# First attention: the division by the softmax sums moved from each tile of weights to the outputs of a head

**Trace summary.** How to read it: one execution, slowest core, us unless ns; L and a number is a source line. 1 busy time by engine, 2 the same in 40 slices (tenths; PEclk the granted TensorE clock), 3 DMA queues, 4 the chain that set the end, 5 groups by cost and what they waited for, 6 DMA issues and landing times. The chain is left out here.

```text
span 3136.5 us, 60190 instructions
## 1 busy us (share of the span) xinstructions
PE 2624.6 (84%) x23772; PEld 1550.9 (49%) x23772; DVE 2258.4 (72%) x5843; ACT 1509.2 (48%) x2444; POOL 846.7 (27%) x591
## 2 busy tenths in 40 slices
PE   0488997997998998899798899979997848988886
PEld 0144544554554554454454454546665634554554
DVE  4787887877877878778787788755665434688776
ACT  1565764765765766666576576424331012222221
POOL 1533343243333333433333324200000312111100
PEclk6699998998999999999999999989886888999998
DMA  3243144054055055044124314314001651021100
GB/s 93 78 115 78 44 133 102 8 156 115 2 149 129 2 135 142 2 124 113 42 78 122 79 38 133 75 55 169 28 21 57 229 174 47 15 74 41 41 7 20
DMA packets 154230, 256.00 MB, mean 82 GB/s; under 512 B 26687, under 2 KB 99032, under 8 KB 145368
## 3 DMA queue, kind: packets, MB, share of 16 engines
q1 hardware_dynamic: 150878, 243.77, 28.0%
q0 software_dynamic: 3072, 8.39, 0.8%
HBM read 156.34 MB, written 95.79 MB: 80 GB/s over the span
## 5 line engine op out<-in xcount | busy, mean ns | idle before, releaser
L894 ACT ACTIVATE eb<-bank,small 128x512 f32<-128x512 f32 x512 | 352.8, 689 | 557.7 <-DVE junk L947 555.0
L820 PE MATMUL bank<-kT,qbd 128*32 128x512 f16 x6144 | 432.6, 387 | 61.7 <-ACT eb L894 61.5
L947 DVE TENSOR_SCALAR_CACHE_REDUCE junk<-bank 128x512 f16<-128x512 f32 x512 | 350.7, 685 | 166.8 <-PE bank L820 152.5
L840 PE MATMUL bank<-feat,kron 128*128 128x512 f16 x1536 | 425.4, 387 | 0.0
L956 DVE SCALAR_TENSOR_TENSOR pb<-bank,eb 128x512 f32<-128x512 f32 x512 | 350.5, 685 | 11.2 <-issue 9.7
L852 PE MATMUL bank<-ident,pb 128*128 128x128 f32 x2048 | 320.1, 280 | 18.1 <-DVE pb L961 17.8
L961 DVE TENSOR_SCALAR pb<-pb,small 128x512 f32<-128x512 f32 x512 | 321.9, 629 | 18.0
L852 PEld LDWEIGHTS bank<-ident,pb 128*128 128x128 f32 x2048 | 256.9, 144 | 140.2 <-DVE pb L961 61.1
L906 ACT ACTIVATE ptT<-bank 128x512 f32<-128x512 f32 x512 | 305.1, 596 | 5.7 <-PE bank L852 5.4
L862 PE MATMUL bank<-ptT,vv 128*64 128x64 f32 x8192 | 277.9, 229 | 0.7 <-ACT ptT L906 0.7
L838 PE MATMUL bank<-sepB,sepA 128*128 128x512 f16 x512 | 202.0, 394 | 86.3 <-DVE pb L956 84.3
(11 more groups left out here) (294 smaller groups left out, 4353.4 us busy)
## 6 DMA issues: line engine op xcount, KB each, us to landing
feat_scratch<-stage SPq DMA_DIRECT2D x64, 1024.0 KB, 6.4
feat<-feat_scratch SPq DMA_DIRECT2D x64, 1024.0 KB, 10.7
stage<-in_boxT SPq DMA_DIRECT2D x32, 256.0 KB, 16.3
w1e<-in_w1T SPq DMA_DIRECT2D x8, 1024.0 KB, 6.5
w2e<-in_w SPq DMA_DIRECT2D x8, 1024.0 KB, 10.2
stage<-in_ctxT SPq DMA_DIRECT2D x8, 512.0 KB, 21.8
stage<-in_boxT SPq DMA_DIRECT2D x32, 128.0 KB, 14.4
xin<-in_x SPq DMA_DIRECT2D x8, 512.0 KB, 11.3
```

Of the source, the lines that this page charges most:

```text
L820: last = pe.matmul(Sb[t % 2][32 * i:32 * i + 32, :], qbd[:, g, x, i, j, :], kT[:, y, 4 * g + i, :], start=(x == y), stop=(x == 1))
L840: last = pe.matmul(G, kron[:, x, HT * g:HT * (g + 1), :].rearrange("p h i -> p (h i)"), feat[:, q % SLOTS, j, y, :], start=False, stop=(x ...
L894: act.activation(eb[:, t % 2, :], Sb[t % 2][:, :], ACT.Exp, bias=small[:, t % 2, 3:4], scale=LOWER).then_inc(s["exp"])
L947: dve.tensor_scalar(junk[:, t % 2, :], Sb[t % 2][:, :], -LOWER, None, ALU.mult, ALU.min, accum_out=small[:, t % 2, 3:4]).then_inc(s["top"])
```

**Old kernel.**

| what | value |
|---|---|
| measured time, median of 3 | 3135.71 us (3135.18 to 3141.86) |
| profiled execution: own time, span | 3138.28 us, 3136.5 us |
| TensorE busy | 2624.6 us (84%) |
| VectorE busy | 2258.4 us (72%) |
| ScalarE busy | 1509.2 us (48%) |
| GpSimd busy | 846.7 us (27%) |
| copy of a 128x256 output out of PSUM (line 918, ScalarE) | 383 ns mean |
| reciprocal of a 128x1 column (line 959, VectorE) | 164 ns mean |

**Computes.**

```python
def _L0_xattn_ref(queries, keys, values, boxes, Wq, bq, Wk, bk, Wv, bv, Wo, bo, Wg, bg):
    emb = box_relational_embedding(boxes)
    g = jax.nn.relu(jnp.einsum('bnmd,hd->bhnm', emb, Wg) + bg[None, :, None, None])
    q = (queries @ Wq.T + bq).reshape(b, nq, H, D_K).transpose(0, 2, 1, 3)
    k = (keys @ Wk.T + bk).reshape(b, nk, H, D_K).transpose(0, 2, 1, 3)
    v = (values @ Wv.T + bv).reshape(b, nk, H, D_V).transpose(0, 2, 1, 3)
    a = jnp.einsum('bhqd,bhkd->bhqk', q, k) / jnp.sqrt(jnp.float32(D_K))
    mn = jax.nn.softmax(jnp.log(jnp.clip(g, 1e-06, None)) + a, axis=-1)
    out = jnp.einsum('bhqk,bhkd->bqhd', mn, v).reshape(b, nq, H * D_V)
    return out @ Wo.T + bo
...
x = x + jnp.tanh(g_xattn[0]) * _L0_xattn_ref(_layernorm(x, axis=-1), ctx_1024, ctx_1024, fside_BxSx4_0, ...)
```

**Modification.** The tile of weights is no longer scaled, and the transposes wait only for its sum of rows. In place of the scaling VectorE multiplies a constant 128x64 pattern by the reciprocals, and one fp32 product with a constant 128x128 pattern spreads these over the free half of the PSUM bank that holds the outputs, in the layout of the outputs. After each group of values (four tiles) ScalarE copies the spread factors to SBUF, VectorE multiplies the outputs by them into an SBUF tile, and the split into two halves reads that tile in place of PSUM. The constant patterns come in by one more transfer at the start. A scratch output of line 947 has one buffer in place of two, with a wait for the tile before; an unused constant is dropped.

```diff
--- before.py
+++ after.py
@@ -111,7 +111,6 @@
     with ExitStack() as top:
         bank = [top.enter_context(nc.psum_tensor(f"bank{i}", [P, 512], F32)) for i in range(8)]
         ident = sb(top, "ident", [P, P])
-        ones_mean = sb(top, "ones_mean", [P, P])
         gates = sb(top, "gates", [P, 4])
         tanh_g = sb(top, "tanh_g", [P, 4])
         cols = sb(top, "cols", [P, len(COLS)])
@@ -126,7 +125,6 @@
             sp.dma_start(ident[:, :], o("ident")).then_inc(s0["const_in"], 16)
             sp.dma_start(cols[:, :], o("cols")).then_inc(s0["const_in"], 16)
             sp.dma_start(gates[:, :], o("gates").partition_broadcast(P)).then_inc(s0["const_in"], 16)
-            dve.memset(ones_mean[:, :], 1.0 / D)
             dve.memset(eps_col[:, :], EPS)
             act.wait_ge(s0["const_in"], 48)
             act.activation(tanh_g[:, :], gates[:, :], ACT.Tanh)
@@ -148,8 +146,11 @@
             ptT = sb(ctx, "ptT", [P, 2, KT, HT, 64])
             eb = sb(ctx, "eb", [P, 2, S])
             pb = sb(ctx, "pb", [P, 2, S])
-            junk = sb(ctx, "junk", [P, 2, S], F16)
+            junk = sb(ctx, "junk", [P, 1, S], F16)
             small = sb(ctx, "small", [P, 2, 4])
+            spread = sb(ctx, "spread", [P, P + 64])
+            shares = sb(ctx, "shares", [P, 2, 64])
+            whole = sb(ctx, "whole", [P, 4, 64])
             xin = sb(ctx, "xin", [P, QB, D])
             lnstat = sb(ctx, "lnstat", [P, QB, 6])
             lnmv = sb(ctx, "lnmv", [P, QB, 2])
@@ -206,7 +207,7 @@
                 at = 4 * S * (p % 2)
                 return slot32[1 + p // 2][:, at:at + 4 * S].rearrange("p (m f k) -> p m f k", m=2, f=2)[:, :, k, :]
 
-            s = Signals(nc, ctx, "w_in setup cleared bo_mm bias_in S top exp G stt rec prob tr ev pv o_hi o_lo diag "
+            s = Signals(nc, ctx, "w_in setup cleared bo_mm bias_in S top exp G stt rec prob tr ev pv o_norm o_whole o_hi o_lo norm_mm diag "
                         "ln_stat ln_aggr ln_root ln xT xhi xlo k_mm k_hi k_lo q_mm q_hi q_lo v_mm v_out wo_mm res x1_out "
                         "raw_in xin_in xres_in xbo chi clo rb size ab clip log t round r sep_log sep_arg sep_rnd "
                         "sep_r sep_sin sep_step sep_b sep_a sep_in0 sep_in sepA fold sin cos hi lo lo_odd f0 f1 f2 f3 f4 f5 f6 f7 st_even st_odd sep_out", "x_")
@@ -241,17 +242,18 @@
                 sp.dma_start(bgb, o("bg").partition_broadcast(P)).then_inc(s["w_in"], 16)
                 sp.dma_start(box_lo, o("box_lo")).then_inc(s["w_in"], 16)
                 sp.dma_start(box_hi, o("box_hi")).then_inc(s["w_in"], 16)
+                sp.dma_start(spread[:, :], o("spread")).then_inc(s["w_in"], 16)
                 sp.dma_start(bo_g[:, :], o("bo").partition_broadcast(P)).then_inc(s["w_in"], 16)
 
             def setup_pe():
-                pe.wait_ge(s["w_in"], 176)
+                pe.wait_ge(s["w_in"], 192)
                 bv = COLS.index(("bv", 0))
                 wo = w32["wo"].rearrange("p (a n) -> p a n", a=PAIRS)
                 matmul(bank[0][:, 0:D], [(cols[:, bv + a:bv + a + 1].to_broadcast([P, P]), wo[:, a, :])
                                          for a in range(PAIRS)]).then_inc(s["bo_mm"])
 
             def setup_act():
-                act.wait_ge(s["w_in"], 176)
+                act.wait_ge(s["w_in"], 192)
                 for n in ("wq", "wk", "wv", "wo"):
                     act.activation(next(halves(n)), w32[n], ACT.Copy, scale=RAISE[n]).then_inc(s["setup"])
 
@@ -266,7 +268,7 @@
                 dve.tensor_scalar(bk_s[:, :], cols[:, bk:bk + PAIRS], RAISE["wk"], None, ALU.mult)
                 dve.tensor_scalar(tx0_s[:, :], TX0, 1.0 / RAISE["wo"], None, ALU.mult)
                 dve.memset(ones16, 1.0)
-                dve.wait_ge(s["w_in"], 176)
+                dve.wait_ge(s["w_in"], 192)
                 dve.wait_ge(s["setup"], 4)
                 step.n = 4
                 for n in ("wq", "wk", "wv", "wo"):
@@ -843,7 +845,7 @@
 
             def turn_pe(b, u):
                 N = TILES * b + u
-                pe.wait_ge(s["prob"], N + 1)
+                pe.wait_ge(s["stt"], N + 1)
                 if u >= 2:
                     pe.wait_ge(s["ev"], N - 1)
                 elif u == 0:
@@ -852,10 +854,18 @@
                     last = pe.transpose(Tb[u % 2][:, kt * P:(kt + 1) * P], pb[:, u % 2, kt * P:(kt + 1) * P], ident[:, :])
                 last.then_inc(s["tr"])
 
+            def norm_pe(b, u):
+                N, v = TILES * b + u, u // 4
+                pe.wait_ge(s["prob"], N + 1)
+                if u % 4 == 0 and v >= 2:
+                    pe.wait_ge(s["o_whole"], VG * b + v - 1)
+                pe.matmul(norm_tile(v)[:, :, QT * (u % 4):QT * (u % 4 + 1)], spread[:, 0:P],
+                          shares[:, u % 2, :].rearrange("p (a i) -> p a i", a=4), start=True, stop=True).then_inc(s["norm_mm"])
+
             def values_pe(b, v):
                 pe.wait_ge(s["ev"], TILES * b + 4 * v + 4)
                 if v >= 2:
-                    pe.wait_ge(s["o_lo"], VG * b + v - 1)
+                    pe.wait_ge(s["o_whole"], VG * b + v - 1)
                 for i, kt, h in product(range(HT // 2), range(KT), range(2)):
                     n = 2 * i + h
                     head = HT * (v // 2 % HG) + n
@@ -876,6 +886,7 @@
                         tokens_pe(b + 1, 0)
                     if 2 <= t < TILES + 2:
                         turn_pe(b, t - 2)
+                        norm_pe(b, t - 2)
                     if b + 1 < B:
                         if t == TILES:
                             tokens_pe(b + 1, 1)
@@ -913,9 +924,19 @@
             def out_tile(v):
                 return Ob[v % 2][:, 0:4 * 64].rearrange("p (a q) -> p a q", a=4)
 
+            def norm_tile(v):
+                return Ob[v % 2][:, 4 * 64:8 * 64].rearrange("p (a q) -> p a q", a=4)
+
+            def norm_act(b, v):
+                N = VG * b + v
+                act.wait_ge(s["pv"], N + 1)
+                if N:
+                    act.wait_ge(s["o_lo"], N)
+                act.activation(whole[:, :, :], norm_tile(v), ACT.Copy).then_inc(s["o_norm"])
+
             def out_act(b, v):
-                act.wait_ge(s["pv"], VG * b + v + 1)
-                act.activation(out_place(v, 0), out_tile(v), ACT.Copy).then_inc(s["o_hi"])
+                act.wait_ge(s["o_whole"], VG * b + v + 1)
+                act.activation(out_place(v, 0), whole[:, :, :], ACT.Copy).then_inc(s["o_hi"])
 
             def batch_act(b):
                 for t in range(TILES + 4):
@@ -923,6 +944,8 @@
                         exp_act(b, t)
                     if 2 <= t < TILES + 2:
                         turned_act(b, t - 2)
+                    if t >= 6 and (t - 6) % 4 == 0:
+                        norm_act(b, (t - 6) // 4)
                     if t >= 7 and (t - 7) % 4 == 0:
                         out_act(b, (t - 7) // 4)
                     if b + 1 < B:
@@ -942,9 +965,11 @@
             def top_dve(b, t):
                 N = TILES * b + t
                 dve.wait_ge(s["S"], N + 1)
+                if N:
+                    dve.wait_ge(s["top"], N)
                 if t >= 2:
                     dve.wait_ge(s["exp"], N - 1)
-                dve.tensor_scalar(junk[:, t % 2, :], Sb[t % 2][:, :], -LOWER, None, ALU.mult, ALU.min,
+                dve.tensor_scalar(junk[:, 0, :], Sb[t % 2][:, :], -LOWER, None, ALU.mult, ALU.min,
                                   accum_out=small[:, t % 2, 3:4]).then_inc(s["top"])
 
             def prob_dve(b, u):
@@ -958,11 +983,20 @@
                 dve.wait_ge(s["stt"], N + 1)
                 dve.reciprocal(small[:, w, 1:2], small[:, w, 0:1]).then_inc(s["rec"])
                 dve.wait_ge(s["rec"], N + 1)
-                dve.tensor_scalar(pb[:, w, :], pb[:, w, :], small[:, w, 1:2], None, ALU.mult).then_inc(s["prob"])
+                if N >= 2:
+                    dve.wait_ge(s["norm_mm"], N - 1)
+                dve.tensor_scalar(shares[:, w, :], spread[:, P:P + 64], small[:, w, 1:2], 1.0, ALU.mult,
+                                  ALU.mult).then_inc(s["prob"])
+
+            def whole_dve(b, v):
+                N = VG * b + v
+                dve.wait_ge(s["o_norm"], N + 1)
+                dve.tensor_tensor(whole[:, :, :], out_tile(v), whole[:, :, :], ALU.mult).then_inc(s["o_whole"])
 
             def out_dve(b, v):
                 dve.wait_ge(s["o_hi"], VG * b + v + 1)
-                dve.tensor_tensor(out_place(v, 1), out_tile(v), out_place(v, 0), ALU.subtract).then_inc(s["o_lo"])
+                dve.tensor_tensor(out_place(v, 1), whole[:, :, :], out_place(v, 0),
+                                  ALU.subtract).then_inc(s["o_lo"])
 
             def batch_dve(b):
                 for t in range(TILES + 5):
@@ -973,6 +1007,8 @@
                     if t < 2:
                         value_dve(b, 2 * t + 4)
                         value_dve(b, 2 * t + 5)
+                    if t >= 7 and (t - 7) % 4 == 0:
```

(4 more changed lines are left out.)

**Predicted.** TensorE was taken to set the pace in the first attention (busy 224.41 us of 250). Product +70, late features +5 and VectorE relief -60 summed to +15 us, 3150 us; predicted 3148 us, range 3090 to 3195.

**Outcome.** The kernel now needs 3.5% more time.

| | time, median | to the kernel before |
|---|---|---|
| before | 3137.66 us (4 runs) | 1 |
| after | 3246.52 us (3241.18 to 3251.91, 4 runs) | 1.0346, 95% interval 1.0323 to 1.0368 |

The changed kernel is 109 us slower; the forecast was 10 us more and a range up to 3195 us. The two profiled executions lie 103 us apart (spans of 3136.5 and 3239.3 us). Their first attention, from the first scores (158.1 us before, 158.7 after) to the end of the last product with the values (2082.8 and 2186.7), takes 1924.7 and 2028.0 us, 103 us more, and what follows takes 1054 and 1053 us. So all of the difference lies in the first attention.

A forecast was written before the change was run, and what follows sets the result against it.

The forecast's parts named there:

- the forecast's term for this copy: ScalarE, first attention: 128 copies of 0.383 us wait for the values ahead of feature work, adding 5 us.
- +70 us for the new product: TensorE, first attention: of 77 us for 512 small fp32 products, 70 us fall where TensorE is full.
- -60 us for the relief of VectorE: First attention: VectorE, net 185 us relieved, gives back 60 of the 102 us TensorE waits for weighting and scaling.
- The price of the product: TensorE, first attention: each fp32 product with 128x128 weights and 64 columns takes 0.15 us, 77 us in all.
- about nine tenths falls where TensorE is full: TensorE, first attention: of the new products' 77 us, about nine tenths, 70 us, meets a full engine.
- The strongest other way: First attention: nearly all 102 us of waits vanish, product costs about 40 us; about 3080 us; chance of faster 0.36.

**Why the forecast missed: the copy's place in ScalarE's order.**

**The main cause.** The change put a ScalarE instruction that waits for the end of the product with the values (the copy of the spread factors) ahead of feature work (a table load, two sines, a table load back) that before had begun during that product. In the kernel before, ScalarE started this work 0.9 us before the values ended and delivered the next exponential 3.8 us after; with the change it delivered it 5.2 us after. TensorE runs two tiles ahead of the exponential and could take 3.8 us almost without a wait (0.21 us), but not 5.2 us (1.22 us). Two runs show that the place is the cause: with the copy and what follows it one step later in its engine's order the changed kernel took 3168.8 us in place of 3246.5, 78 us less; and the kernel before, with nothing but ScalarE's half of the split moved to that place, took 3215.7 us in place of 3138.4, 77 us more. That is 7 tenths of the slowdown of 109 us.

The waits of 1.22 us, four in a batch, make 39 us where the kernel before has 5, so they alone are not the 78 us. In the traces of the changed kernel with the copy early and late, the steps from the 8th to the 23rd tile of a batch differ by 40 us over the 8 batches and those from the 36th to the last by 32 us. In the later ones ScalarE loads tables four more times for the logarithm and back, again with the copy ahead of it. Why these later steps cost what they do was not followed up.

**The step that failed** is the forecast's term for this copy: it "stands in its order ahead of feature work and waits for the values, so I add 5 us". The mechanism was named, and its size was missed by a factor of about 15. The reason given was that ScalarE is free a third of the time. That average says nothing here: what counts is the slack of the next exponential at the steps with two table loads. The two other terms of the sum, +70 us for the new product and -60 us for the relief of VectorE, were too high and too hopeful, as follows.

**The price of the product**, one small fp32 product a tile on TensorE, was forecast as 0.15 us a tile, 77 us in all, of which 70 us would be felt. The distance from scores to scores of two tiles side by side is 2.34 us with the change (1358.24 to 1360.58 us) and 2.17 us before, so the duration was near: 0.17 us, 87 us in all. One of the two figures behind the estimate was misread: 0.26 us is one record of an fp32 product of 256 columns, and that line has 512 records for 256 products, so a product takes 0.52 us. But the kernel before with this product alone, on constants, took 3165.8 us against 3139.9, 26 us more, and leaving it out of the changed kernel saved 35 us (25 us with the copy later). The rest went into waits of TensorE: in the kernel with the product alone the idle time before the scores fell from 61.7 to 41.3 us, before the transposes from 18.1 to 8.6, before the gains from 86.3 to 73.7. The step that failed here is "about nine tenths falls where TensorE is full", taken as the share that is felt: TensorE was busy for 90% of a stretch of 250 us, but a product placed in a full stretch still shortens the next wait that another engine ends, and three to four tenths of the 87 us were felt.

**The relief** was forecast as 60 us back, from a net 185 us less on VectorE. The kernel before without the scaling at all, nothing put in its place, took 3073.9 us, 66 us less; so 60 us is about what the whole removal gives, and it needs all 322 us. The change's own relief is smaller: the small scaling takes 388 ns on average and not 164, 198.7 us in place of 84, and VectorE's busy time fell by 76 us (2258.4 to 2182.3). The changed kernel without the product and with the copy later took 3143.4 us, no gain over the kernel before but a loss of 0.13% (0.03 to 0.23%): what stands in the place of the scaling took back the 66 us and 5 more. That is the small scalings, the copies, the multiplications, the longer chain to the split, and a scratch buffer that is single now. Which of these took how much was not separated, so this miss of 65 us, nearly as large as that for the copy's place, has a size and no shown cause.

**The ledger**, from the runs, each taken against the kernel before that ran beside it: no scaling -66; the work in its place, without product and with the copy late, +71; the product +24; the copy's place +80: together 109 us. Each item is the difference of two runs in a row of steps from one kernel to the other, so the sum must close, and an item depends on the order (with the copy early the product is 35 us). The forecast had -60 for the first two together, +70 for the product and +5 for the place: 75 us too little for the place, 65 too little for the work in the scaling's stead, 46 too much for the product. The last of these hid part of the first two.

**The strongest other way**, 3080 us, rested on the relief taking away nearly all waits for VectorE. Even without any scaling TensorE still waited 64.9 us before the gains for the weighting, where it was 84.3 us.

**What to carry to other kernels.**

An instruction that waits for another engine, put into a queue that runs in order, costs what stands behind it and not its own 0.38 us: look on the timeline at which work now starts during that wait, and how late its consumers then are. Moving such a line by one step was worth 78 us here, two to three times the price of the new product (25 to 35 us). A work item added to the fullest engine can cost less than its duration where others stop that engine (26 of 87 us here), and taking 322 us of instructions from the second engine gave back 66 us.

**What the runs showed of the hardware beyond what was expected.**

A VectorE instruction of 64 fp32 columns, SBUF to SBUF, takes 0.25 us alone, but its mean is 388 ns and its longest 1224 ns. The long ones end with a GpSimd instruction: of the 512 small scalings 125 take over 0.3 us, and every one of these ends 0.05 or 0.06 us after a GpSimd instruction, while the 374 that overlap none take 0.25 us each. Changed kernel, timeline of VectorE's small scaling (988) and GpSimd:

```profile
...
1360.67 0.25 DVE L988 TENSOR_SCALAR shares<-spread,small 128x64 f32<-128x64 f32 x1
...
1365.66 2.37 POOL L377 TENSOR_TENSOR feat<-feat,stage 128x1024 f32<-128x1024 f32 x1 [13.36 <-DVE stage L436]
...
1367.27 0.82 DVE L988 TENSOR_SCALAR shares<-spread,small 128x64 f32<-128x64 f32 x1 [0.27 <-DVE small L984]
...
1368.76 2.38 POOL L377 TENSOR_TENSOR feat<-feat,stage 128x1024 f32<-128x1024 f32 x1 [0.73 <-DVE stage L436]
...
1370.14 1.06 DVE L988 TENSOR_SCALAR shares<-spread,small 128x64 f32<-128x64 f32 x1
```

At 1360.67 GpSimd is idle, and the scaling takes 0.25 us. The other two start while GpSimd works and end at 1368.09 and 1371.20, each 0.06 us after GpSimd's instruction (1368.03 and 1371.14). At 0.25 us each the 512 small scalings would take 131 us, and they took 198.7; the rest is in these longer ones. And alone an eighth of the columns takes half of the time (0.25 us against 0.49 us for the scaling of 512 columns in the kernel before). Together 64 columns in place of 512 saved only 38% of the time. The Trainium skill, SBUF — State Buffer, section "SBUF: two separate sides", says that VectorE in a two-port mode and GpSimd share a pair of ports, that whichever starts first holds it for its whole instruction, and that the other is blocked. The trace agrees with these ends; in which mode the scaling runs, it does not show.

An fp32 product is two records in the trace for the small product (1024 for 512 products, each 254 ns with overlap), and an fp32 transpose is one. The product with the values is likewise 64 records for the 32 products of a group, not 64 products. So the price of an fp32 product can't be read from the mean of one record. Here the distance of two tiles gave it, 0.17 us for 64 columns:

```profile
...
1358.24 0.83 PE L822 MATMUL bank<-kT,qbd 128*32 128x512 f16 x12
...
1360.58 0.83 PE L822 MATMUL bank<-kT,qbd 128*32 128x512 f16 x12
```

A table load takes 1283 ns, as the Trainium skill says in ScalarE: Activation LUTs, section "What ACT_TABLE_LOAD costs". The same section adds about 1380 ns of drain for every switch; in the trace of the kernel before the load ends at 1213.14 and the exponential starts at 1213.15, and the instruction ahead of the load ends at 1211.84, 0.02 us before it starts. Here the measurement decides: a switch between sine and exponential costs 1.3 us.
